# Where the plain score pair stands against the values' product in a four-stage conditioned block

**Profile.** How to read it: one execution, slowest core, us unless ns; L and a number is a source line. 1 busy time by engine, 2 the same in 40 slices (tenths; PEclk the granted TensorE clock), 3 DMA queues, 4 the chain that set the end, 5 groups by cost and what they waited for, 6 DMA issues and landing times.

```text
span 1142.4 us, 18663 instructions
## 1 busy us (share of the span) xinstructions
PE 1067.7 (93%) x6950; PEld 727.4 (64%) x6950; DVE 714.2 (63%) x1076; ACT 630.3 (55%) x987; POOL 378.7 (33%) x314
## 2 busy tenths in 40 slices
PE   5649999999998889999999999999999999989978
PEld 2127887787865435666676666566666666646768
DVE  1356877676577787656666667665676665664242
ACT  0216767767666666555646656655564665564431
POOL 0014457455440742314222412332321242132243
PEclk9758999999999999999999999999999999999989
DMA  9991111100311521211311221121131122100000
GB/s 338 407 270 59 38 38 38 38 19 36 95 50 44 177 85 63 75 38 38 125 42 37 86 73 40 66 75 41 35 130 39 38 87 72 39 10 2 10 11 19
DMA packets 49049, 86.37 MB, mean 76 GB/s; under 512 B 9024, under 2 KB 21312, under 8 KB 46720
## 3 DMA queue, kind: packets, MB, share of 16 engines
q1 hardware_dynamic: 44480, 80.99, 20.7%
q10 hardware_dynamic: 4480, 4.20, 1.5%
HBM read 61.82 MB, written 23.07 MB: 74 GB/s over the span
## 4 chain that ended last, share of the span: by engine, by line
PE 66%; DVE 3%; ACT 3%; issue 2%; POOL 1%; DMA 0%; SPq 0%; POOLq 0%; ACTq 0%; DVEq 0%
PE fill_pair L81 13%; PE bank L1277 11%; PE fill_pair L82 10%; PE fill_pair L83 10%; PE score_pair L1265 8%; PE score_pair L1246 5%; PE bank L1285 2%; ACT probs L1535 1%; PE score_pair L81 1%; PE score_pair L83 1%; PE score_pair L82 1%; PE bank L1316 1%; PE bank L413 1%; PE bank L1201 1%; DVE maxes L1686 1%
## 5 line engine op out<-in xcount | busy, mean ns | idle before, releaser
L1686 DVE TENSOR_REDUCE maxes<-score_pair 128x2 f32<-128x1024 f32 x238 | 291.5, 1225 | 198.4 <-PE score_pair L1246 197.5
L1535 ACT ACTIVATE probs<-score_pair 128x1024 f32<-128x1024 f32 x250 | 255.3, 1022 | 196.3 <-PE score_pair L1265 196.3
L1858 POOL TENSOR_TENSOR hid_lo<-full_c,hid_hi 128x512 fp32r<-128x512 f32 x64 | 83.2, 1300 | 267.2 <-ACT hid_hi L1565 267.2
L81 PE MATMUL fill_pair<-act_t_hi,wt_hi 128*128 128x256 f32 x512 | 156.9, 306 | 1.4 <-DVE act_t_hi L1663 1.4
L82 PE MATMUL fill_pair<-act_t_lo,wt_hi 128*128 128x256 f32 x512 | 145.3, 284 | 0.0
L83 PE MATMUL fill_pair<-act_t_hi,wt_lo 128*128 128x256 f32 x512 | 145.0, 283 | 0.0
L1277 PE MATMUL bank<-probs,v 128*32 128x512 f32 x1024 | 137.2, 608 | 0.3 <-ACT probs L1535 0.2
L81 PEld LDWEIGHTS fill_pair<-act_t_hi,wt_hi 128*128 128x128 f32 x512 | 98.2, 192 | 59.8 <-issue 57.2
L1265 PE MATMUL score_pair<-stack_q,stack_k 49*128 49x512 f32 x500 | 124.4, 494 | 6.6 <-ACT probs L1535 6.3
L81 PE MATMUL score_pair<-up_hi,h_hi 128*128 128x512 f32 x256 | 106.2, 415 | 2.2 <-POOL h_lo L867 2.2
L83 PE MATMUL score_pair<-up_hi,h_lo 128*128 128x512 f32 x256 | 101.4, 396 | 0.0
(11 more groups left out here) (185 smaller groups left out, 2027.5 us busy)
## 6 DMA issues: line engine op xcount, KB each, us to landing
qk_scratch<-split SPq DMA_DIRECT2D x32, 512.0 KB, 2.8
stack_q<-qk_scratch SPq DMA_DIRECT2D x192, 64.0 KB, 2.2
stack_k<-qk_scratch SPq DMA_DIRECT2D x192, 64.0 KB, 2.2
stage<-wdd_t SPq DMA_DIRECT2D x8, 1024.0 KB, 9.0
stage<-wdu_t SPq DMA_DIRECT2D x8, 1024.0 KB, 11.7
xt<-x_t SPq DMA_DIRECT2D x8, 512.0 KB, 3.8
xres<-x SPq DMA_DIRECT2D x8, 512.0 KB, 5.4
wt_raw<-pieces SPq DMA_DIRECT2D x8, 512.0 KB, 4.2
```

What stands on the lines that cost most here:

```text
L81: pe.matmul(out, left[0], right[0], start=start, stop=False)
L1535: act.activation(probs[:, t % 2, 2 * jj:2 * jj + 2, :], pair[:, :, :], ACT.Exp, scale=DH ** -0.5).then_inc(exp_ready, 1)
L1686: dve.tensor_reduce(out[:, :, 4 * jj + t], pair[:, :, :], axis=AX.X, op=ALU.max).then_inc(max_ready, 1)
L1858: pool.tensor_tensor(out, value, hi, ALU.subtract)\
```

**Timings so far.**

| what | value |
|---|---|
| time, median of 3 (lowest to highest) | 1146.51 us (1146.17 to 1147.24) |
| the profiled execution, its time / its span | 1144.19 us / 1142.4 us |
| TensorE matmul (PE), busy | 1067.7 us, 93% |
| VectorE (DVE), busy | 714.2 us, 63% |
| ScalarE (ACT), busy | 630.3 us, 55% |
| GpSimd (POOL), busy | 378.7 us, 33% |
| plain pairs, L1246 matmuls | x476, mean 404 ns |
| transposed pairs, L1265 matmuls | x500, mean 494 ns |
| values' products, L1277 matmuls | x1024, mean 608 ns |

**Reference program.**

```python
attn = softmax(scale * einsum('bnqd,bnkd->bnqk', q, k), axis=-1)   # 16 heads of 16
o = einsum('bnqk,bnkd->bnqd', attn, v)
x = x + a_alpha * (o.transpose(0, 2, 1, 3).reshape(b, l, dm) @ W_o.T)
h = ada_rmsnorm(x, t, ffn_gamma_w, ffn_beta_w)
return x + f_alpha * (silu(h @ gate_w.T) * (h @ hidden_w.T) @ out_w.T + out_b)
```

**Change tried.** In bodies b >= 1 the call that issues the plain pair moves from directly behind the transposed pair to behind the values' product. In steps without a values' product the order is as it was, and body 0 keeps its order. The same matmuls run, with the same waits.

```diff
                     elif attend:
                         scores_t(b, g, i)
-                        if entry or step + LEAD < STEPS:
+                        if b == 0:
                             scores(*ahead(b, step))
...
                     if i == 0 and (leave if g == 0 else attend):
                         weigh_values(*((b - 1, 3, 3) if g == 0 else (b, g - 1, 3)))
                     if attend and i in (2, 4, 6):
                         weigh_values(b, g, i // 2 - 1)
+                    if b and attend and (entry or step + LEAD < STEPS):
+
+                        scores(*ahead(b, step))
                     if i == negate_at(b, g) and attend and (entry or g < 3):
                         max_transpose(*((b, g + 1) if g < 3 else (b + 1, 0)))
```

**Effect.** The kernel now needs 3.5% more time.

The changed kernel takes 1185.58 us (median of four runs, 1182.69 to 1191.96) against 1146.34 us (median of four, 1145.62 to 1147.24): 1.0349 times as long, 95% interval 1.0306 to 1.0393, or 39.2 us. The direction was as forecast; the time lies above the range. The profiled execution took 1186.61 us, its span is 1184.8 us, 42.4 us over the span of before.

The account below looks back on a forecast made before the run. The prediction took TensorE to bound the kernel: 21.2 us for lone pairs, perhaps 3 us less lost in existing waiting, perhaps 3 us more behind later maxima, about 21 us in sum: 1167.5 us, range 1155 to 1178 us.

Parts of the forecast that it names:

- TensorE sets the pace: In the middle bodies, where the change acts: TensorE is busy 119.20 of 120 us, so its matmul order decides the time.
- A lone pair costs 0.43 us and not 0.33, in 106 steps: Changed even steps of bodies 1 to 7: both parted pairs at 0.43 us, 0.20 us more a step, 21.2 us.
- 3 us lost in the waiting of the first and last bodies: First and last changed bodies: existing waiting there absorbs part of the added time, perhaps 3 us less.
- 3 us of waits behind the later maxima: Plain pair about 1.1 us later delays VectorE's maxima; fills and odd steps' plain pairs may wait, perhaps 3 us in all.

**Why the prediction named the direction and missed the size.**

The change was forecast to cost 21 us, 1167.5 us in all, with 1155 to 1178 us as the range; it cost 39.2 us. The main cause of the measured outcome is in two parts. Parting the two score pairs costs 0.19 us in each of 106 steps, 20.1 us. Delaying the plain pair by 1.1 us makes VectorE's maxima late, what is queued behind them is late too, and TensorE waits for it 2.25 us in a middle body: 13.5 us if each of six bodies loses as much, and 0.8 us in body 7, about 14 us together.

**TensorE sets the pace: right for the parted pairs.** In a middle body of the kernel before it was busy 119.20 of 120 us at a granted clock of 1.00, and what its order costs by itself went into the time.

**A lone pair costs 0.43 us and not 0.33, in 106 steps: right.** The forecast took this from the one place where the old kernel has a lone pair, past its last plain pair. After the change a values step without a wait runs 0.43 + 0.99 + 0.43 = 1.85 us from start to start against 1.66 us. With the change in ten of the sixteen steps alone, all without waits, a middle body grew by 1.92 us, ten times 0.19. That kernel took 1159.14 us, 14.5 us more than the kernel before, which ran beside it at 1144.62; 67 steps of 0.19 us are 12.7 us, and the other 1.8 us lie outside the middle bodies. With both pairs moved behind the product, side by side, the pairs and the product took 1.67 us again.

What goes with the 0.19 us is one more weight load that comes late. In the old order the loads of the transposed pair, the product and the fill start together with their matmuls, and the plain pair's, under a pair of the same shape, 0.22 us ahead of its own. Behind the values' product, whose weights use the array as four strips of 32 columns, the plain pair's load starts 0.01 us ahead, and so all four are late. The Trainium skill, page "TensorEngine Tiling (Array Packing)", section "Tiling Modes", Key Properties, states that changing the tiling mode drains TensorE. By that, a step has four changes of mode where it had three; the trace agrees, with 0.19 us for the one more. No run told the drain from the load that starts late: every new neighbour here is also another mode, so why a lone pair costs more is not shown.

**3 us lost in the waiting of the first and last bodies: wrong.** Hardly any of it was lost there: 14 of the 16 two-step stretches of body 1 grew by 0.17 us or more, and the body by 5.8 us in all, more than a middle one. In body 7 two of the ten steps lost about 0.3 us between them. In the sum this term had cancelled the next one.

**3 us of waits behind the later maxima: this is the step that failed.** It was put in as a guess and was about 14 us. That the late maxima are the cause is shown by reordering VectorE alone: with the operations that release TensorE placed ahead of the maxima in five steps, and one in a sixth, the same TensorE order took 1171.62 us, 1.0237 times the kernel before and not 1.0349, and a middle body grew by 3.33 us and not 5.28. The same reordering in the old kernel took 1148.34 us, 1.0029 times, so it is no gain of its own. The Trainium skill, page "PSUM — Partial Sum Buffer", section "Engine vs sequencer instructions", states that VectorE's queue is strictly first in, first out. The trace agrees: VectorE idles 2.03 us in front of the maxima of step 26 while the MLP's product stands behind them, and after the swap that product ends 1.08 us into the step where it ended at 4.40.

Part of this size could have been read from the trace of before. VectorE was busy 65% of the time there (78.57 of 120 us in middle bodies), and the forecast set that share beside TensorE's without following any one handover. What counts is the room of one handover: in step 26 the MLP's product ended at 691.64 us and the fill that overwrites its bank began at 692.37, 0.73 us later, of which the release itself takes 0.05 us (as the trace after has it): 0.68 us of room. The maxima came 1.17 us later into the step, and the fill 0.19 us later by the lone pairs: 1.17 - 0.19 - 0.68 = 0.30 us of wait. In the trace after, that fill starts 4.45 us into the step, 0.30 us behind the 3.96 + 0.19 = 4.15 us at which it would have come. ScalarE's tanh hangs on the same product, and the exponentials behind it, which made steps 26 and 27 together 0.81 us longer in all, beyond the 0.19 us; the room of the one handover gives only the first 0.30 us of that. Six places of a body lose 0.2 to 0.8 us each, and all six went with VectorE's reordering.

**What stays open.** The profiled execution is 42.4 us longer by its span. 20.1 us are the lone pairs and about 14 us the waits. The other 8 us or so lie outside the middle bodies, 2.4 us of it in body 0, whose order did not change. Over bodies 0, 6 and 7 the granted clock was 0.97, 0.98 and 0.95 (stretches of 66.2, 101.6 and 104.9 us), where before it was 1.00, 1.00 and 0.98 (the last over 100.4 us). If the time lost is the share of the clock that is missing, that is about 7 us, an estimate from these stretches. Whether the change brings the lower clock was not tried; the four runs spread over 9 us. The kernel with VectorE reordered keeps such a rest too: it is 27.0 us above the kernel before that ran beside it, of which 20.1 us are the lone pairs and about 2.3 us the reordering's own cost, 0.38 us in each of six bodies, which leaves 4.6 us.

**What to carry to other kernels.**

Count what changes of matmul shape an order makes, and price a new one by the place in the trace where the same shape already stands alone. Then follow each moved matmul to the operation that reads it, and on that engine to everything queued behind: the delay minus the room of that one handover is the first wait (0.30 us in the step followed here, and 0.81 us with what hung on it), however idle the engine is on average. If a producer must come later, let the consumer's engine do the work that releases others first.

**What the runs showed of the hardware.**

A score pair of 512 columns takes 0.33 us from start to start with another pair beside it, and 0.43 us alone; both hold with either kind of pair. The values' product takes 1.00 us whether a fill or a pair follows it. The view's busy share hides most of what the change cost: in body 3, a middle one, TensorE counts as busy for 94.42 of 94.82 us before and for 97.90 of 100.10 us after, so 3.5 of the 5.28 us by which the body grew are booked as work (busy time by stretch, before and after):

```profile
610.41:705.23 94.82, 94.42 (x664) 62.39 (x664) 62.37 (x84) 54.70 (x83) 26.77 (x24) 1.00 0.19 62
623.23:723.33 100.10, 97.90 (x662) 63.68 (x663) 61.62 (x84) 54.83 (x83) 26.72 (x24) 1.00 0.19 59
```
